# Cross-attention values of a key tile as one group of 512 queries, not two of 256

## The edit

The values of a tile are computed as four matmuls of 512 queries, all at the place of the first half, between slots a and b. Slots c and d then follow each other directly. The waits, the buffers and the counts of the semaphores stay as they are; `pv_done` is still raised once for each tile, now ahead of the second pair of scores.

```diff
-            def values(it, j, half):
+            def values(it, j):
                 g = it % NG
                 rows = P if j < NKT - 1 else LASTK
-                if half == 0:
-                    if j == 0 and it:
-                        pe.wait_ge(out_taken, it)
-                    if it == 0 and j == 0:
-                        pe.wait_ge(cv_filled, 2)
-                    pe.wait_ge(exp_done, E_IT * it + G * j + G)
-                at = slice(HALF * half, HALF * (half + 1))
+                if j == 0 and it:
+                    pe.wait_ge(out_taken, it)
+                if it == 0 and j == 0:
+                    pe.wait_ge(cv_filled, 2)
+                pe.wait_ge(exp_done, E_IT * it + G * j + G)
                 for h in range(G):
-                    mm = pe.matmul(o_ps[VW * h:VW * (h + 1), at], s.cv[0:rows, j, G * g + h, :],
-                                   probs[0:rows, (it * STEPS + j) % 2, h, at], start=(j == 0 and half == 0), stop=(j == NKT - 1),
+                    mm = pe.matmul(o_ps[VW * h:VW * (h + 1), :], s.cv[0:rows, j, G * g + h, :],
+                                   probs[0:rows, (it * STEPS + j) % 2, h, :], start=(j == 0), stop=(j == NKT - 1),
                                    skip_group_check=True)
-                if half:
-                    mm.then_inc(pv_done, 1)
+                mm.then_inc(pv_done, 1)
...
                     score_pair(it, j, 0)
                     ring(a)
                     if before is not None:
-                        values(*before, 0)
+                        values(*before)
                     ring(b)
                     score_pair(it, j, 1)
                     ring(c)
-                    if before is not None:
-                        values(*before, 1)
                     ring(d)
-            for half in range(2):
-                values(NIT - 1, STEPS - 1, half)
+            values(NIT - 1, STEPS - 1)
```

More of the change, by code:

```diff
@@ L1031, in attend @@
         QUARTERS = ((0, 402), (402, 802), (802, 1202), (1202, S2P))
-        HALF = BLK // 2
         STEPS = NKT
```

## The program it belongs to

```python
qh, kh, vh = proj(q, W_q, b_q), proj(k, W_k, b_k), proj(v, W_v, b_v)   # 16 heads of 16
scores = jnp.einsum('bhqd,bhkd->bhqk', qh, kh) / jnp.sqrt(jnp.float32(D_K))
scores = jnp.where(mask[:, None, None, :] == 0, jnp.float32(NEG_INF), scores)
attn = jax.nn.softmax(scores, axis=-1)
context = jnp.einsum('bhqk,bhkd->bhqd', attn, vh)
return context.transpose(0, 2, 1, 3).reshape(B, S, D_MODEL) @ W_o.T + b_o
```

## The kernel as it stood

| what | value |
| --- | --- |
| time, median of 3 runs (range) | 1311.96 us (1310.64 to 1312.84) |
| span of the profiled execution | 1304.0 us |
| PE busy over the span | 1252.0 us (96%) |
| DVE busy over the span | 1033.2 us (79%) |
| ACT busy over the span | 873.6 us (67%) |
| scores `e_ps` (L1286), first and last start | 324.7 and 876.1 us |

### Profiler output for the unedited kernel

How to read it: one execution, slowest core, us unless ns; L and a number is a source line. 1 busy time by engine, 2 the same in 40 slices (tenths; PEclk the granted TensorE clock), 3 DMA queues, 4 the chain that set the end, 5 groups by cost and what they waited for, 6 DMA issues and landing times.

```text
span 1304.0 us, 25925 instructions
## 1 busy us (share of the span) xinstructions
PE 1252.0 (96%) x9934; PEld 838.1 (64%) x9934; DVE 1033.2 (79%) x1697; ACT 873.6 (67%) x1673; POOL 280.2 (21%) x432
## 2 busy tenths in 40 slices
PE   7999999998999999999999999998998999999996
PEld 4889889962444444444444444444457999999995
DVE  4678777877899999999999999535666888888884
ACT  3566766722788888888888888763334666667753
POOL 0035444523000200000000000013342333333333
PEclk9999999998899999999999999999998999999998
DMA  5930020064043400000000000104005666666643
GB/s 198 269 45 1 2 58 1 2 74 99 33 56 50 50 2 2 2 2 2 2 2 2 2 2 2 50 17 150 17 14 186 221 196 219 224 204 190 214 116 103
DMA packets 40338, 100.46 MB, mean 77 GB/s; under 512 B 7608, under 2 KB 23540, under 8 KB 33972
## 3 DMA queue, kind: packets, MB, share of 16 engines
q1 hardware_dynamic: 33868, 88.10, 22.5%
q0 software_dynamic: 5856, 8.39, 3.5%
q10 hardware_dynamic: 520, 2.67, 1.7%
HBM read 81.03 MB, written 17.86 MB: 76 GB/s over the span
## 4 chain that ended last, share of the span: by engine, by line
PE 88%; DVE 5%; ACT 3%; POOL 1%; DMA 1%; issue 1%; SPq 0%; ACTq 0%; POOLq 0%; DVEq 0%
PE o_ps L1271 18%; PE gu_ps L89 14%; PE e_ps L1286 11%; PE a_ps L1200 10%; PE d_ps L89 7%; PE scores L89 7%; PE y L89 6%; PE gu_ps L1886 3%; PE turned L672 2%; DVE chunk_max L1382 2%; PE pj L89 1%; ACT xprobs L1370 1%; PE pj L257 1%; PE a_ps L1232 1%; PE a_ps L1221 1%
## 5 line engine op out<-in xcount | busy, mean ns | idle before, releaser
L1370 ACT ACTIVATE xprobs<-e_ps 128x512 f32<-128x512 f32 (+1 forms) x832 | 451.3, 596 | 96.5 <-PE e_ps L1286 91.3
L1382 DVE TENSOR_REDUCE chunk_max<-a_ps 128x2 f32<-128x800 f32 (+1 forms) x512 | 479.7, 988 | 45.6 <-PE a_ps L1200 38.8
L1271 PE MATMUL o_ps<-xprobs,cv 128*32 128x256 f32 (+1 forms) x3328 | 267.8, 394 | 4.8 <-ACT xout_sb L1358 4.3
L1200 PE MATMUL a_ps<-k_stack,q_stack 50*128 50x400 f32 (+1 forms) x768 | 157.5, 397 | 0.0
L1286 PE MATMUL e_ps<-q_stack,k_stack 52*128 52x512 f32 (+1 forms) x624 | 144.3, 444 | 0.0
L1271 PEld LDWEIGHTS o_ps<-xprobs,cv 128*32 128x32 f32 (+1 forms) x3328 | 65.8, 108 | 121.9 <-issue 66.2
L1200 PEld LDWEIGHTS a_ps<-k_stack,q_stack 50*128 50x128 f32 x768 | 73.2, 183 | 80.3 <-issue 34.2
L89 PE MATMUL gu_ps<-xgT,w_parts_gate 128*128 128x256 f32 x768 | 114.7, 286 | 4.4 <-DVE e_product L2177 3.4
L89 PE MATMUL gu_ps<-xgT,w_parts_up 128*128 128x256 f32 x768 | 114.2, 285 | 0.0
L1142 POOL CAST max_part<-neg_max 128x16 fp32r<-128x16 f32 x16 | 3.1, 196 | 483.9 <-DVE neg_max L1396 483.9
L2083 ACT ACTIVATE e_gelu<-gu_ps 128x256 f32<-128x256 f32 x128 | 49.1, 383 | 86.0 <-PE gu_ps L89 86.0
(11 more groups left out here) (283 smaller groups left out, 1832.7 us busy)
## 6 DMA issues: line engine op xcount, KB each, us to landing
w_raw_gate<-in_wg SPq DMA_DIRECT2D x16, 1024.0 KB, 5.2
w_raw_up<-in_wu SPq DMA_DIRECT2D x16, 1024.0 KB, 4.8
w_raw_down<-in_wd SPq DMA_DIRECT2D x16, 1024.0 KB, 4.9
q_stack<-q_parts SPq DMA_DIRECT2D x18, 256.0 KB
k_parts<-cv SPq DMA_DIRECT2D x2, 1602.0 KB
q_parts<-q_part SPq DMA_DIRECT2D x6, 512.0 KB, 3.2
k_stack<-k_parts SPq DMA_DIRECT2D x6, 400.5 KB
k_stack<-k_parts ACTq DMA_DIRECT2D x6, 400.5 KB
```

The lines of the kernel that those rows point to most:

```text
L1200: mm = pe.matmul(a_ps[place["chunk", c] % 2][:, BLK * ab:BLK * ab + b - a], queries(s, n, p)[rows, qt * P:(qt + 1) * P], s.k_stack[p // 4] ...
L1271: mm = pe.matmul(o_ps[VW * h:VW * (h + 1), at], s.cv[0:rows, j, G * g + h, :], probs[0:rows, (it * STEPS + j) % 2, h, at], start=(j == 0 a ...
L1370: act.activation(probs[0:rows, (it * STEPS + j) % 2, h, :], e_ps[at % 3][0:rows, :], ACT.Exp).then_inc(exp_done, 1)
L1382: dve.tensor_reduce(chunk_max[:, it % 2, 2 * pair:2 * pair + 2, qt, quarter], a_ps[at % 2][:, :].rearrange("p (a n) -> p a n", a=2)[:, :, ...
```

## Expected

TensorE was taken to bound the stage before, and a loop with ScalarE after: 208 x (2.83 - 2.59) = 50 us, plus 3 us for accumulator copies, 1312 + 53 = 1365 us. Range 1335 to 1392 us.

## On the chip

Run time went up by 4.4%.

The kernel after takes 1369.61 us (median of four runs, 1367.02 to 1374.68) against 1312.4 us before (four runs too): 57.2 us more, a ratio of 1.0445 with a 95% interval of 1.0423 to 1.0467. The profiled executions are 60.9 us apart (1304.0 and 1364.9 us), and nearly all of it lies in the cross-attention: the scores' first and last start are now 326.5 and 936.7 us, 610.2 us apart against 551.4 before.

What follows compares the result with a forecast made beforehand.

Steps and rivals of the forecast that it cites:

- TensorE bounds the stage before the change: Where the change acts: TensorE issues without a gap, busy 69.43 of every 70 us, at 2.59 us a key tile.
- A group of values of 512 queries takes about 1.0 us where two of 256 took 1.14: Values of a tile: joining two groups saves TensorE one entry and one exit, about 1.0 us instead of 1.14.
- TensorE's own work falls to about 2.2 us a step: Each key-tile step: with the joined values and pieces standing together, TensorE's own work falls to about 2.2 us.
- The new loop binds: Each of 208 steps: ScalarE idles behind the values, TensorE ahead of them; step 2.83 us instead of 2.59.
- The loop runs through two exponentials and the wait of the values: Values, second score pair, its two exponentials (1.09 to 1.10 us), release (0.05), next values, which need all four exponentials.
- A loop of 2.83 us on average: Each step from values to next values: 2.85 to 2.92 us with the chunk, 2.73 without, on average about 2.83.
- 3 us more for the copies of the accumulator: First tile of an iteration: the accumulator's copy (0.59 us) lies in the loop; 16 x about 0.2 = 3 us.
- The way to the other side, VectorE at 2.42 us a step: Steps: exponentials arrive early, the loop doesn't bind, VectorE sets 2.42 us; 35 us saved, 1277 us; chance of faster 0.12.

## Looking back

### Why the prediction was right

The main cause: the change puts all of a tile's values between the two pairs of scores, and so closes a loop in which TensorE and ScalarE take turns instead of working side by side. A step, which handles one tile of 128 keys, grew from 2.59 to 2.89 us (33.64 to 37.54 us for an iteration of 13 steps), and the kernel from 1312.4 to 1369.6 us. The forecast was 1365 us, by the right mechanism, and its nearness owes something to luck: two errors of its loop had opposite signs.

- **TensorE bounds the stage before the change: held.** It was busy 33.35 of 33.64 us in an iteration. Of this number one shouldn't ask more than it tells: after the change it is 34.59 us for the same columns. The Trainium skill, "Perfetto Trace Analysis", section "Identifying the Most-Contended Engine", says that matmul busy time isn't a good measure of how close TensorE is to its roofline, because pipelined matmuls look smaller in the trace; these two numbers agree, as the larger one has more waits between the matmuls. What showed the bound was the chain of waits, which in nearly every step ran through TensorE alone from start to start.
- **A group of values of 512 queries takes about 1.0 us where two of 256 took 1.14, since one entry and exit are saved: held.** It takes 0.99 to 1.00 us. Two groups of 256 directly behind each other take 1.00 us too, and a kernel with these at the place of the one was as slow (1373.6 us). So the saving comes from the one change less between values and other work, and the loss isn't one of the width.
- **TensorE's own work falls to about 2.2 us a step: put too low, as far as it was seen.** With half of each exponential's columns left out in the changed kernel, a step that TensorE alone filled took 2.39 us. The total didn't depend on this term.
- **The new loop binds: held.** Leaving out half of each exponential's columns took 33 us from the changed kernel (1369.6 to 1337.0) and only 14 us from the kernel before (1312.4 to 1298.6). ScalarE is idle more of the time after the change, and yet its duration counts for more.
- **The loop runs through two exponentials and the wait of the values: only half of it.** Between the pieces of the stage TensorE also computes chunks of 400 keys for the iteration ahead: some steps have one on either side of the values, others have none there. The chain goes another way than the forecast: through one exponential (0.59 us), the PSUM bank which it frees (0.04), one more score (0.50) and, where there is a chunk ahead of the values, that chunk (0.18). In steps without chunks beside the values the way that was forecast is its equal: the values start 0.05 us after their last exponential ends. In steps with both it is 0.12 us shorter (0.17 us after). With five score banks instead of three, and half of each chunk's matmuls left out in both, the steps at full clock were 2.66 and 2.90 us against 2.67 and 2.90 (in the longer ones TensorE then also waited 0.44 us for VectorE to free a chunk buffer). With three banks but the values one place later, so that their exponentials were done 1.8 us before, the kernel took 1378.1 us. With five banks and the later place an iteration took 33.6 us, instead of 36.9 with five banks and the values where the change puts them. Either cut alone brings nothing.
- **A loop of 2.83 us on average: 0.06 us short, from two errors that partly cancel.** It measured 2.89. Without chunks beside the values it was put at 2.73 us and took 2.66, because the exponential starts 0.53 us after its score and not 0.59. With chunks it was put at 2.85 to 2.92 us and took 2.97 or 2.98. Up to the first exponential that step went as forecast (1.71 us: values 1.00, chunk 0.28, score to exponential 0.43). The term that was too small is what follows: two exponentials and a release, put at 1.14 to 1.15 us, against 1.26 through the bank, the second score and the chunk ahead of the values. 0.06 us in 208 steps would be 12 us, of which the total shows 4 (57 against 53), because the first and the last steps of the stage lost less.
- **3 us more for the copies of the accumulator: not there.** The first values of an iteration wait for such a copy before and after the change. The step with it is longer than its like by about 0.33 us before and 0.36 us after, so in sixteen iterations the copies cost some 0.5 us more than before.
- **The way to the other side, VectorE at 2.42 us a step: didn't come, and would have paid nothing.** VectorE's reads of the chunks cut to half changed the iteration not at all (37.5 us). With both ways round the loop cut (and half of the chunks' matmuls left out), VectorE did take over, but at 2.59 us a step, the same as the kernel before, not 2.42: with two chunk buffers it ran empty for 0.35 us behind an undivided group of values, and it was busy 30.61 of 33.61 us. The forecast took VectorE's busy time for its period and left such gaps out.

### What to carry to other kernels

Where two engines feed each other through few buffers, a long piece of work split in two and put on both sides of a hand-over isn't overhead: while the one half runs, the other engine makes what the next piece needs. Before joining such halves, add up the loop that results, from the joined piece round to itself, over the other engine, its latency and the buffer's release, and compare it with the step as it is; if it is longer, the difference is lost in every step, and no engine's busy time shows it. Look for every way round the loop, by data and by buffers, as removing one of two equal ones gains nothing.

### What the runs showed of the hardware that was not expected

In the changed kernel with half of each chunk's matmuls left out, and still three score banks, TensorE was slowed to half of its clock in long stretches. Two stretches of that run, one at 0.50 and one that holds both levels (length; PE, PEld, DVE, ACT, POOL busy; granted clock; DMA):

```profile
680.00:750.00 70.00, 69.83 (x243) 26.09 (x246) 40.31 (x47) 34.69 (x67) 0.84 (x4) 0.50 0.00 1
...
750.00:820.00 70.00, 66.40 (x314) 25.30 (x313) 49.91 (x58) 44.18 (x86) 0.42 (x2) 0.80 0.00 1
```

In the stretch at 0.50 (1.2 GHz) TensorE finished 243 matmul instructions in 70 us, 3.5 a microsecond. The same matmuls with five score banks ran at 194 in 36.87 us, 5.3 a microsecond, at 1.00. Successive iterations of the three-bank run took 38.7, 39.8, 56.1 and 56.5 us in turn, and the whole run 1508.90 to 1588.72 us, 139 to 219 us more than the changed kernel, though its steps at full clock were no longer. So this kernel does less work than the changed one and takes longer.

From 582 to 612 us the clock was 1.00 and TensorE was busy 27.7 of the 30 us; in the 12 us after that the granted clock was 0.72 on average. The same kernel with five banks was busy 25.4 us in the same 30 at 1.00; it held 1.00 in most of the stage (36.87 us an iteration) and showed 0.91 in some iterations (39.62 us). Why the one held it and the other didn't is open. An experiment that takes work from TensorE has to be read with the granted clock beside it.
